# Expert stages of a two-layer mixture-of-experts network: tiles projected two ahead and turned three ahead, biases copied on chip

## The edit

The rings for transposed tiles (`xt`) and the up block (`up`) go from 2 to 4, and the gate buffer from one to two. A step now transposes tile j + 3, makes the hidden chunks of tile j + 1, finishes tile j and projects tile j + 2 up. Two tiles share the four PSUM banks of the up projection, two chunks to a bank, and PE signals once for two chunks. The two bias transfers of each tile are replaced by two copies from the resident biases: by ACT in the first stage and by DVE in the second, the engine that also copies the up block there.

```diff
 RING = 8
+AHEAD = 4
...
-    up = sb("up", [C, 2, 4 * C], F32)
+    up = sb("up", [C, AHEAD, 4 * C], F32)
...
-    xt = sb("xt", [C, 2, SLOT], F32)
+    xt = sb("xt", [C, AHEAD, SLOT], F32)
...
-    gate = sb("gate", [C, 2, SLOT], F32)
+    gate = sb("gate", [C, 2, 2, SLOT], F32)
...
-    turned, xt_copied, g_ready, v_ready, gated = sem("turned"), sem("xt_copied"), sem("g_ready"), sem("v_ready"), sem("gated")
+    turned, xt_copied, g_ready, gated = sem("turned"), sem("xt_copied"), sem("g_ready"), sem("gated")
...
-    LOADS = 16 * 3
-
-    def over_tiles(eng, turn, first, finish):
...
-        def at(step, group, r):
+    LOADS = 16
+
+    def over_tiles(eng, turn, up_project, middle, finish):
+
+
+        def at(stage, group, r):
             group, r = group + r // RING, r % RING
-            step(RING * group + r, r, r % 2, RING // 2 * group + r // 2, group)
-
-        last = (TILES - 1) // RING
-        at(turn, 0, 0)
-        at(first, 0, 0)
-        at(turn, 0, 1)
-        with eng.Fori(0, last) as group:
-            for r in range(RING):
-                at(first, group, r + 1)
-                at(turn, group, r + 2)
-                at(finish, group, r)
-        left = TILES - last * RING
-        for r in range(left):
-            if r + 1 < left:
-                at(first, last, r + 1)
-            if r + 2 < left:
-                at(turn, last, r + 2)
-            at(finish, last, r)
+            stage(RING * group + r, r, group)
+
+        for r in range(2):
+            at(turn, 0, r)
+            at(up_project, 0, r)
+        at(turn, 0, 2)
+        at(middle, 0, 0)
+
+        def step(group, r):
+            for stage, ahead in ((turn, 3), (middle, 1), (finish, 0), (up_project, 2)):
+                if not isinstance(group, int) or RING * group + r + ahead < TILES:
+                    at(stage, group, r + ahead)
+
+        for r in range(2):
+            step(0, r)
+        groups = (TILES - 3 - 2) // RING
+        with eng.Fori(0, groups) as group:
+            for r in range(2, RING + 2):
+                step(group, r)
+        for r in range(2, TILES - groups * RING):
+            step(groups, r)
 
...
+    def take_biases(copy, e, r):
+
+        copy(rec[:, r, 0:4], biases[:, bass.ds(e, 1), :].rearrange("c o n -> c (o n)"))
+        return copy(rec[:, r, 4:], down_biases[:, bass.ds(e, 1), :].rearrange("c o n -> c (o n)"))
+
+    def first_use(j, n):
+        return isinstance(j, int) and j < n
...
             def load(j, r):
-                e = sp.value_load(table[0:1, 0, bass.ds(j, 1)], min_val=0, max_val=E - 1)
                 u = sp.value_load(table[0:1, 1, bass.ds(j, 1)], min_val=0, max_val=UNITS_XD - 1)
-                sp.dma_start(rec[:, r, 0:4], biases[:, bass.ds(e, 1), :].rearrange("c o n -> c (o n)")).then_inc(loaded[r], 16)
-                sp.dma_start(rec[:, r, 4:], down_biases[:, bass.ds(e, 1), :].rearrange("c o n -> c (o n)")).then_inc(loaded[r], 16)
                 sp.dma_start(xr[:, r].rearrange("t q r -> t (q r)"),
                              xd_dram[bass.ds(u * SLOT, SLOT), :].rearrange("(t q) r -> t (q r)", q=SQ)).then_inc(loaded[r], 16)
...
-            def turn(j, r, p, h, i):
+            def turn(j, r, i):
                 pe.wait_ge(loaded[r], (i + 1) * LOADS)
-                pe.wait_ge(xt_copied, 2 * h)
+                if not first_use(j, 2):
+                    pe.wait_ge(xt_copied, j - 1)
                 for q in range(SQ):
-                    ins = pe.transpose(bank[:, p, q * C:(q + 1) * C], xr[:, r, q, 0:C], w["ident"])
+                    ins = pe.transpose(bank[:, r % 2, q * C:(q + 1) * C], xr[:, r, q, 0:C], w["ident"])
                 ins.then_inc(turned, 1)
...
-            def first(j, r, p, h, i):
+            def up_project(j, r, i):
+                a = r % AHEAD
                 pe.wait_ge(xt_copied, j + 1)
                 pe.wait_ge(w_copied, j + 1)
                 for f in range(4):
-                    if not (isinstance(j, int) and j == 0):
-                        if second:
-                            pe.wait_ge(h_ready, (j - 1) * 4 + f + 1)
-                        elif f % 2:
-                            pe.wait_ge(h_ready, (j - 1) * 2 + f // 2 + 1)
-                        else:
-                            pe.wait_ge(gated, (j - 1) * 2 + f // 2 + 1)
-                    ins = pe.matmul(bank[:, 2 + f, 0:SLOT], up[:, p, f * C:(f + 1) * C], xt[:, p, :], start=True, stop=True)
-                    ins.then_inc(g_ready if second or f % 2 == 0 else v_ready, 1)
-
-            def finish(j, r, p, h, i):
+                    if f % 2 == 0 and not first_use(j, 2):
+                        pe.wait_ge(h_ready, (j - 2) * NH + (f + 2) * NH // 4)
+                    ins = pe.matmul(bank[:, 2 + 2 * (r % 2) + f // 2, f % 2 * SLOT:(f % 2 + 1) * SLOT],
+                                    up[:, a, f * C:(f + 1) * C], xt[:, a, :], start=True, stop=True)
+                    if f % 2:
+                        ins.then_inc(g_ready, 1)
+
+            def finish(j, r, i):
                 e = pe.value_load(table[0:1, 0, bass.ds(j, 1)], min_val=0, max_val=E - 1)
                 pe.wait_ge(h_ready, (j + 1) * NH)
-                pe.wait_ge(y_copied, 2 * h)
+                if not first_use(j, 2):
...
-            over_tiles(pe, turn, first, finish)
...
-            def turn(j, r, p, h, i):
+            def turn(j, r, i):
                 if second:
                     return
                 e = act.value_load(table[0:1, 0, bass.ds(j, 1)], min_val=0, max_val=E - 1)
-                if not (isinstance(j, int) and j < 2):
-                    act.wait_ge(h_ready, (j - 1) * NH)
-                act.activation(up[:, p], wres[:, bass.ds(e, 1), 0:W2].rearrange("c o n -> c (o n)"), ACT.Copy).then_inc(w_copied, 1)
-
-            def first(j, r, p, h, i):
-                if not (isinstance(j, int) and j == 0):
-                    act.wait_ge(y_ready, j - 1)
+                if not first_use(j, AHEAD):
+                    act.wait_ge(g_ready, (j - AHEAD + 1) * 2)
+                act.activation(up[:, r % AHEAD], wres[:, bass.ds(e, 1), 0:W2].rearrange("c o n -> c (o n)"), ACT.Copy)
+                take_biases(lambda to, of: act.activation(to, of, ACT.Copy), e, r).then_inc(w_copied, 1)
+
+            def middle(j, r, i):
+                p = r % 2
                 for f in range(NH):
-                    act.wait_ge(g_ready, j * NH + f + 1)
+                    column = f % 2 * SLOT if second else 0
+                    at = bank[:, 2 + 2 * p + (f // 2 if second else f), column:column + SLOT]
                     if second:
-                        act.activation(hidden[:, p, f, :], bank[:, 2 + f, 0:SLOT], ACT.Gelu,
-                                       bias=rec[:, r, f:f + 1]).then_inc(h_ready, 1)
+                        if f % 2 == 0:
+                            if f == 0 and not first_use(j, 2):
+                                act.wait_ge(y_ready, j - 1)
+                            act.wait_ge(g_ready, j * 2 + f // 2 + 1)
+                        act.activation(hidden[:, p, f, :], at, ACT.Gelu, bias=rec[:, r, f:f + 1]).then_inc(h_ready, 1)
                     else:
-                        if f == 0:
-                            act.wait_ge(h_ready, j * 2)
-                        act.activation(gate[:, f, :], bank[:, 2 + 2 * f, 0:SLOT], ACT.Silu,
-                                       bias=rec[:, r, 2 * f:2 * f + 1]).then_inc(gated, 1)
-
-            over_tiles(act, turn, first, nothing)
+                        if f == 0 and not first_use(j, 2):
+                            act.wait_ge(h_ready, (j - 1) * 2)
+                        act.wait_ge(g_ready, j * 2 + f + 1)
+                        act.activation(gate[:, p, f, :], at, ACT.Silu, bias=rec[:, r, 2 * f:2 * f + 1]).then_inc(gated, 1)
+
+            over_tiles(act, turn, nothing, middle, nothing)
...
-            def turn(j, r, p, h, i):
+            def turn(j, r, i):
+                a = r % AHEAD
+                dve.wait_ge(turned, j + 1)
                 if second:
                     e = dve.value_load(table[0:1, 0, bass.ds(j, 1)], min_val=0, max_val=E - 1)
-                    if not (isinstance(j, int) and j < 2):
-                        dve.wait_ge(h_ready, (j - 1) * NH)
-                    dve.tensor_copy(up[:, p], wres[:, bass.ds(e, 1), 0:W2].rearrange("c o n -> c (o n)")).then_inc(w_copied, 1)
-                dve.wait_ge(turned, j + 1)
-                if second:
-                    dve.tensor_scalar(xt[:, p, :], bank[:, p, 0:SLOT], w["ln"][:, 0:1], w["ln"][:, 1:2],
+                    dve.tensor_scalar(xt[:, a, :], bank[:, r % 2, 0:SLOT], w["ln"][:, 0:1], w["ln"][:, 1:2],
                                       ALU.mult, ALU.add).then_inc(xt_copied, 1)
+                    if not first_use(j, AHEAD):
+                        dve.wait_ge(g_ready, (j - AHEAD + 1) * 2)
+                    dve.tensor_copy(up[:, a], wres[:, bass.ds(e, 1), 0:W2].rearrange("c o n -> c (o n)"))
```

(44 more changed lines are left out.)

## The computation

```python
# layer 0 and layer 1 of the network; the kernel computes all of it
x = x + conv0(ln_c(x));  t = tokens(x)
t = t + moe0(ln_t(t));   x = image(t)
x = x + conv1(ln_c(x));  t = tokens(x)
t = t + moe1(ln_t(t));   x = image(t)

# moe0: 8192 tokens of 128 channels, 8 experts, top 2
h = xf @ w1[e] + b1[e]                       # 256
g = silu(h @ wg[e] + bg[e]) * (h @ wv[e] + bv[e])
out += gates[:, e:e+1] * (g @ w2[e] + b2[e])

# moe1: the same tokens, 8 experts, top 2
h = gelu(xf @ w1[e] + b1[e])                 # 512
out += combine[:, e:e+1] * (h @ w2[e] + b2[e])
```

## Where the time went without the edit

| what | value |
|---|---|
| timed runs, median of 3 | 2293.36 us (2291.95 to 2298.7) |
| profiled execution, span | 2495.0 us |
| PE busy in the span | 2001.3 us (80%) |
| DVE busy | 1432.7 us (57%) |
| ACT busy | 1092.3 us (44%) |
| up matmuls (L1202), both stages | 286.6 us, 1136 records |
| down matmuls (L1211), both stages | 141.8 + 80.5 us, 1136 + 568 records |

### One profiled run, no edit

The page is one execution under the profiler, slowest core; times in us unless marked ns, Lnnn a source line. Parts: engine busy times, 40 slices in busy tenths (PEclk is TensorE's granted clock), DMA queues, the critical chain, the costliest instruction groups (busy, mean ns, idle before and its releaser), DMA issues. The chain is left out here.

```text
span 2495.0 us, 41046 instructions
## 1 busy us (share of the span) xinstructions
PE 2001.3 (80%) x13306; PEld 1090.0 (44%) x13307; DVE 1432.7 (57%) x3154; ACT 1092.3 (44%) x1682; POOL 753.8 (30%) x883
## 2 busy tenths in 40 slices
PE   5759999898999899986588886986597871699894
PEld 2421223232232223223376664654365541588883
DVE  4779888686878687713155555742444453234444
ACT  4530666564656465763133443431143431334343
POOL 1240003332333334243244552000004445345442
PEclk9865999998999899987699998999889885799996
DMA  3844132323232322011333333222011321232325
GB/s 133 201 169 68 19 51 26 60 27 60 27 60 26 60 32 55 16 40 58 93 83 83 88 89 119 76 93 67 8 36 50 107 60 56 69 80 76 82 68 213
DMA packets 134782, 180.00 MB, mean 72 GB/s; under 512 B 44592, under 2 KB 87856, under 8 KB 132336
## 3 DMA queue, kind: packets, MB, share of 16 engines
q1 hardware_dynamic: 116208, 138.25, 23.3%
q0 software_dynamic: 18432, 39.88, 4.7%
HBM read 99.04 MB, written 69.01 MB: 67 GB/s over the span
## 5 line engine op out<-in xcount | busy, mean ns | idle before, releaser
L775 DVE TENSOR_REDUCE mx<-bank 128x1 f32<-128x512 f32 x1024 | 640.3, 696 | 140.3 <-PE bank L546 90.3
L722 ACT ACTIVATE P<-bank 128x1024 f32<-128x1024 f32 x512 | 498.0, 1021 | 412.9 <-PE bank L648 327.0
L546 PE MATMUL bank<-ks,qs 96*128 96x512 bf16 x1024 | 374.6, 415 | 62.7 <-DVE mx L775 44.3
L1286 POOL DMA_INDIRECT results<-yo,places x284 | 273.9, 964 | 359.6 <-DVE yo L1276 274.8
L648 PE MATMUL bank<-qs,ks 99*128 99x512 bf16 x1024 | 310.9, 387 | 14.3 <-ACT P L722 13.2
L1202 PE MATMUL bank<-xt,up 128*128 128x256 f32 x1136 | 286.6, 397 | 41.9 <-DVE xt L1253 20.8
L628 PE MATMUL bank<-P,vt 128*32 128x512 f32 x2048 | 277.5, 614 | 1.6 <-ACT P L722 1.6
L2285 POOL DMA_INDIRECT dispatched<-planes,places x128 | 123.1, 962 | 479.0 <-DVE stats L2129 356.3
L1202 PEld LDWEIGHTS bank<-xt,up 128*128 128x128 f32 x1136 | 211.6, 196 | 76.8 <-issue 36.0
L546 PEld LDWEIGHTS bank<-ks,qs 96*128 96x128 bf16 x1024 | 100.8, 99 | 305.7 <-DVE mx L775 204.0
L648 PEld LDWEIGHTS bank<-qs,ks 99*128 99x128 bf16 x1024 | 77.4, 98 | 299.1 <-ACT P L722 195.9
(11 more groups left out here) (298 smaller groups left out, 2582.3 us busy)
## 6 DMA issues: line engine op xcount, KB each, us to landing
xr<-dispatched SPq DMA_DIRECT2D x142, 130.0 KB
qk_parts<-parts SPq DMA_DIRECT2D x16, 768.0 KB, 5.1
qs<-qk_parts SPq DMA_DIRECT2D x84, 128.0 KB
ks<-qk_parts SPq DMA_DIRECT2D x84, 128.0 KB
v_turned<-vt SPq DMA_DIRECT2D x8, 1024.0 KB, 5.6
vt<-v_turned SPq DMA_DIRECT2D x8, 1024.0 KB
bands<-results SPq DMA_DIRECT2D x32, 256.0 KB, 3.8
y<-results SPq DMA_DIRECT2D x32, 256.0 KB
```

What stands on the lines that cost most here:

```text
L546: pe.matmul(bank[:, slot, :], qs[par][0:KB, h, c * C:(c + 1) * C], ks[par][0:KB, h, half * HALF:(half + 1) * HALF], start=True, stop=True) ...
L722: act.activation(P[:, x % SLOTS, :], bank[:, 2 * pair:2 * pair + 2, :] .rearrange("p a t -> p (a t)"), ACT.Exp).then_inc(probs_ready, 1)
L775: dve.tensor_reduce(mx[:, k // 2, k % 2:k % 2 + 1], bank[:, slot, :], AX.X, ALU.max).then_inc(unit_freed, 1)
L1286: pool.indirect_dma_start(yd_dram, bass.IndirectOffsetOnAxis(places[:, p, q:q + 1], 0), yo[:, p, q, :], None).then_inc(sent[p], 16)
```

## A guess before measuring

PE was taken to bound both expert stages; 28 us less in the first and 21 in the second made about 49, counted as 46: 2293.4 - 46 = 2247 us, range 2224 to 2274.

## On the chip

Change in run time: -1.6%.

The changed kernel takes 2255.47 us (median of 4 runs, 2251.88 to 2255.97) against 2292.65 us before: ratio 0.9835, 95% interval 0.9819 to 0.985, or 37 us less.

A forecast was written before the change was run, and what follows sets the result against it.

The forecast's parts named there:

- The two small transfers leave the queue, which isn't on the path: Both expert stages: dropping two bias transfers per tile was taken to matter only through their replacement copies; no size given.
- PE runs first and sets the pace: Both expert stages: PE was taken as the pacing engine, at about 3.86 us per tile in the first, 4.26 in the second.
- Each hand-over gets a whole step more: Both expert stages: tiles projected two and turned three ahead, to recover part of some 76 us of PE waits.
- PE alone needs 3.20 us per tile in the first stage: First expert stage: PE's step where nothing holds it, about 227 us for 71 tiles.
- Second stage 21 us less: Second expert stage: 3.9 us per tile expected after the change, 277 us in all, 21 less.
- The stalls that I counted: PE's waits in the expert stages of the first profile: some 43 + 33 = 76 us, not all expected back.
- My 28 us for this stage: First expert stage: 3.4 us per tile expected after the change, 242 us in all, 28 less.
- the sum from 49 to 46 us: Both expert stages: about 49 us gained together, counted as 46 because the profiled span exceeded the timed runs.

The follow-up runs named there:

- second profile of the kernel before: The kernel before, unchanged, run once more for a profile of usual length: 2295.18 us, with a profiled span of 2293.3 us.

## Looking back

### Why the prediction was partly right, and where it failed

**Direction and size.** Forecast were 46 us less, 2247 us; measured are 37 us less, 2255.47 us, within the range. That the sum came so near is in part luck: the terms behind it were wrong in part, and their errors offset each other. The first stage gave 6 us more than counted (34 for 28), the second 26 us less (5 lost for 21 gained), and some 8 us of the timed gain lie outside both stages.

**Main cause.** In the first expert stage two limits lay almost on top of each other, and the change removes both. SyncE, which issues the loads, needed 3.3 us for each tile's: two register loads and three transfers. The old order of the steps, one tile projected ahead, took 3.19 us per tile even with that load relieved, in a ring through ACT: the up projection, ACT's two gates, ACT's copy of the next tile's up block, the next up projection. With both limits gone PE goes on at 2.84 us. The four combinations show it, with the bias copies as a further case (first stage from the first transpose to the last down matmul, one profile each; times against the kernel before in the same session):

| kernel | time us (ratio) | first stage us |
|---|---|---|
| before | 2292.65 | 241.2 |
| new order, bias transfers kept | 2293.51 (1.0003) | 242.1 |
| old order, loads relieved, biases of later tiles left out | 2281.35 (0.9955) | 230.5 |
| old order, loads relieved, bias copies on ACT | 2297.82 (1.0025) | 250.4 |
| new order with bias copies: the change | 2255.47 (0.9835) | 206.8 |

Relief of SyncE alone gives 10.7 us in the stage, the new order alone gives nothing, and both give 34.4 us. By mean periods, with 3.34 us for SyncE: (3.34 - 3.19) x 71 = 11 us for the first limit alone, and (3.34 - 2.84) x 71 = 36 us for both.

**"The two small transfers leave the queue, which isn't on the path": this step failed,** and with it, for the first stage, "PE runs first and sets the pace". I looked at the engines that compute, and never at how long SyncE takes to issue. With the transfers kept, the new order took 2293.51 us, all of the gain lost; its loads were issued every 3.3 us. With three register loads per tile added on SyncE to the changed kernel, and no transfer, the time rose to 2275.74 us. The sign in the trace was an absence: SyncE has no wait for a free buffer in the first stage before, and 101.2 us of such waits after. The Trainium skill, "DMA: Bandwidth & Descriptors", section "Issuing engines are not separate DMA queues", says that the time to initiate a transfer is usually small relative to the transfer itself. Transfer by transfer the trace agrees: after the change one issue takes 0.34 us, beside 2.1 us from issue to landing. What set the pace is that one SyncE issues one after the other: 0.50 + 0.50 + 0.44 us for the three issues of a tile before, and 3.3 us with the register loads. The Trainium skill, "Perfetto Trace Analysis", section "What 'DMA-bound' means", names the issuing engine's sequencer as one of the places where a kernel can be bound, with its track full of DMA slices. The trace agrees on the place; the slices fill only 1.44 of 3.3 us, and much of the rest is register loads, each recorded with about 0.27 us and with operations on registers behind it.

**"Each hand-over gets a whole step more": held, but it pays only with the loads relieved.** PE is busy for the whole of 50 us in the middle of the first stage after the change, 46.0 us before. In the old order the bias copies ate up the relief: PE waited 26.1 us for them and the kernel took 2297.82 us (2281.35 us with the loads relieved and no copies). With the second pair of banks and the longer rings but the old order it took 2370.19 us: the gates then start 1.16 us after the up projection, not 0.73, and the ring through ACT is 3.91 us long. So the copies, which cost the changed kernel's PE no wait, are free there because they are made well ahead (three tiles; fewer in the new order were not tried).

**"PE alone needs 3.20 us per tile in the first stage": mis-sized.** The step of 3.20 us, read where no wait was listed, has the length of the ring through ACT (3.19 us with SyncE relieved), which leaves gaps under 0.3 us in PE that the profile mostly puts down to no engine. In the very stretch that I had read, ACT's copy ran from 1249.09 to 1249.72 us and the next projection started at 1249.95. With both limits gone a step takes 2.84 us. My 28 us for this stage came out as 34.4 us.

**"Second stage 21 us less": failed.** It became 5.0 us longer. In the second profile of the kernel before PE is already busy without a gap there (100.00 us of 100 between 2100 and 2200 us), at 3.73 us per step, more than SyncE's 3.3 us; the changed kernel's step is 3.74 us. The stalls that I counted were of the one long execution whose profile I had, 2495.0 us where timed runs took 2293; I scaled the sum only from 49 to 46 us for it. The 5 us are the start: the first down matmul comes 13.4 us after the first transpose (1924.0 to 1937.4), not 8.0 us (1971.7 to 1979.7). Two tiles are projected first, and PE waits 2.21 and 1.92 us for DVE's copies ahead of them. Each of the two takes 3.75 us, against 1.89 us later, with a granted clock of 0.53 on average from 1920 to 1940 us, so mostly at the lower of the two levels (1.2 and 2.4 GHz); before the change only the first took so long (3.68 us) and the second took 1.99 us. The rows, the window from the second profile of the kernel before and the two projections from the kernel after:

```profile
2100.00:2200.00 100.00, 100.00 (x697) 93.13 (x696) 49.25 (x135) 47.30 (x108) 51.77 (x55) 1.00 0.33 91
...
1926.93 3.75 PE L1207 MATMUL bank<-xt,up 128*128 128x256 f32 x8 [2.21 <-DVE rec L1161]
...
1933.03 3.75 PE L1207 MATMUL bank<-xt,up 128*128 128x256 f32 x8 [1.92 <-DVE rec L1161]
```

**What stays open.** The two stages together give 29.4 us in the profiles, the timed runs 37 us, the two spans 43.4 us. The two profiled executions are single ones and differ by 6 us more than the medians. The rest lies in stages whose code is the same: the first expert stage begins 5.5 us earlier and the stretch between the two takes 553.7 us, not 561.5. In the profiles of the other runs that stretch takes 555.6 to 561.8 us. What sets this wasn't tried.

### What to carry to other kernels

Ask of every load loop how long its issuing engine needs for one turn, register loads included, and compare that with the pace of the engine it feeds: an issuer that never waits for a free buffer is the first to suspect, however idle the DMA engines are (busy 0.38 of the time between 1250 and 1300 us here). Where two limits are nearly equal, undoing either alone shows little (here 10.7 us and nothing, of 34.4), so test the pair in all four combinations before calling one of them harmless. Compare the span of a profile with the timed runs first; stalls of an execution that is 9% too long are no reserve to count on.

### What was unexpected of the hardware

A turn of the load loop costs SyncE far more than its issues. With three transfers and two register loads it took 3.3 us, with one and one 1.11 us when nothing held it (issues at 1163.62 and 1164.73 us in the kernel after). The load of one register from the table is recorded with 0.269 us, and operations on registers with 0.05 to 0.16 us each follow it. Three more of these loads per tile, with one transfer, made the period 3.07 us over the first stage's 71 loads.
